# Graph attention and product-key attention on one core: the row tiles of the graph placed inside the first head's steps

## The diff under test

The graph's 26 row tiles leave the prologue, but for three. Row t + 3 is transposed, multiplied, passed through the ELU and normalized within step t of head 0, and VectorE makes the mask and the maximum of row t + 4 first in that step. The leaky maximum is made from a Relu pass of ScalarE and one pass of VectorE over the row, where it was one pass of VectorE over two scaled copies. Rows live in two tiles of their own instead of the gather buffers; the row of `prow` that head 0 gives up holds the Relu. The deviations come from Ln and Exp in place of Sqrt and a reciprocal, with one activation table loaded by hand. The weights Wq and Wo come by DMA head by head instead of all at the start. The order of work in heads 1 to 7 stays.

```diff
-    FIRST = 4
+    AHEAD = 3
+        rows = [row0[:, :], pk[:, :, :, :].rearrange("p a b d -> p (a b d)")[:, 0:NP]]
+        wpk, kpk = pk[0:DK, 0, :, :], pk[0:DK, 1, :, :]
+        hTs = prT[:, :, 0:2 * P]
+        hn = prT[:, :, 2 * P:4 * P].rearrange("p b (q d) -> p b q d", d=D)
+        WTs, wa2 = oT, oS
+        graph_e = prow[:, 1, :]
         @block.sync
+            def load_adj(r, count):
+                adjs = rows[r % 2].bitcast(i32)
+                sp.dma_start(adjs[0:SPLIT, 0:N], adj[r * P:r * P + SPLIT, :]).then_inc(adj_loaded[r % 2], 16)
+                sp.dma_start(adjs[SPLIT:count, 0:N], adj[r * P + SPLIT:r * P + count, :])\
+                    .then_inc(adj_loaded[r % 2], 16)
+            sp.dma_start(wpk, wqpkT.rearrange("s h k c -> k (s h) c")).then_inc(pk_loaded, 16)
+            sp.dma_start(kpk, keysT.rearrange("s h k n -> k (s h) n")).then_inc(pk_loaded, 16)
+            load_adj(0, P)
+            sp.dma_start(wq_now[:, :], Wq[:, 0:D]).then_inc(wq_loaded, 16)
+            sp.dma_start(wo_now[:, :], Wo[0:D, :]).then_inc(wo_loaded, 16)
+            sp.wait_ge(simw_ready, H)
+            load_adj(1, P)
+            for r in range(2, NT):
+                sp.wait_ge(t_ps, row_turn(r - 2, GC - 1) + 1)
+                load_adj(r, P if r < full else REST)
+            for h in range(1, H):
+                sp.wait_ge(q_ps, h * NT)
+                sp.dma_start(wq_now[:, :], Wq[:, h * D:(h + 1) * D]).then_inc(wq_loaded, 16)
+                sp.wait_ge(y_ps, h * NT)
+                sp.dma_start(wo_now[:, :], Wo[h * D:(h + 1) * D, :]).then_inc(wo_loaded, 16)
         @block.tensor
+            def graph_row(r):
+                pe.wait_ge(g_exp, r + 1)
...
+                        one = mm(psO[:, 0:D], prT[:, n % 2, b * P:(b + 1) * P], Whx[:, j, 0:D],
+                                 start=(j == 0), stop=(j == NT - 1))
+                    one.then_inc(pv_done, 1)
+            def turn_norm2(r):
+                pe.wait_ge(norm2_ready, r + 1)
+                pe.wait_ge(norm2T_ready, r)
+                tr(ps_q, hn2[:, r % 2, :], ident[:, :]).then_inc(norm2T_ps, 1)
+                pe.wait_ge(norm2T_ready, r + 1)
+            for r in range(AHEAD):
+                graph_row(r)
+                turn_norm2(r)
+                if r:
+                    pe.wait_ge(sims_ready, r)
+                find_sims(0, r, psY[:, 0:PS * NK])
...
+                def next_sims(t):
+                    pe.wait_ge(sims_ready, h * NT + (t + 3))
+                    pe.wait_ge(s_ready, h * NCH + (chunk_at[t] + 1))
+                    find_sims(h + (t + 3) // NT, (t + 3) % NT, sims_bank(t))
                 for t, there in steps_of(first, last):
                     if there(-3):
                         project(t - 3)
-                    if there(3):
-                        pe.wait_ge(sims_ready, h * NT + (t + 3))
-                        pe.wait_ge(s_ready, h * NCH + (chunk_at[t] + 1))
-                        find_sims(h + (t + 3) // NT, (t + 3) % NT, sims_bank(t))
+                    if there(3) and not first:
+                        next_sims(t)
                     if there(0):
...
+                    if first and t + AHEAD < NT:
+                        graph_row(t + AHEAD)
                     if there(-2):
                         attend(t - 2)
+                    if first and t + AHEAD < NT:
+                        pe.wait_ge(q_ready, t + 1)
+                        turn_norm2(t + AHEAD)
+                    if first:
+                        next_sims(t)
                     if there(0):
                         score(t, there(3))
         @block.scalar
+            nc.scalar.preload_act_table_set("natural_log_exp_and_others")
+            def deviations(n, tiles):
+                act.wait_ge(var_ready, n + 1)
+                nc.scalar.activation(lnv[:, tiles], mv[:, tiles, 1], ACT.Ln, bias=epsc[:, 0:1]).then_inc(lnv_ready, 1)
+                act.wait_ge(lnv_ready, n + 1)
+                nc.scalar.activation(rstd[:, tiles], lnv[:, tiles], ACT.Exp, scale=-0.5).then_inc(rstd_ready, 1)
...
+            def row_relu(r):
+                act.wait_ge(gneg_ready, r)
+                nc.scalar.activation(graph_e[:, 0:N], wh2[:, 0:N], ACT.Relu, bias=Whx[:, r, D:D + 1])\
+                    .then_inc(g_relu, 1)
+            def row_weights(r):
+                act.wait_ge(gneg_ready, r + 1)
+                nc.scalar.activation(rows[r % 2][:, 0:N], rows[r % 2][:, 0:N], ACT.Exp, scale=1.0 - ALPHA,
+                                     bias=gneg[:, r % 2:r % 2 + 1], accum_out=gsum[:, r % 2:r % 2 + 1])\
+                    .then_inc(g_exp, 1)
+                if r + 1 < NT:
+                    row_relu(r + 1)
+            def row_out(r):
+                for c in range(GC):
+                    n = row_turn(r, c)
                     w = min(C, NT - C * c) * P
+                    act.wait_ge(pv_done, n + 1)
+                    act.wait_ge(t_ps, n + 1)
+                    copy(prT[:, n % 2, 0:w], psT[n % 2][:, 0:w]).then_inc(pT_ready, 1)
+                act.wait_ge(grec_ready, r + 1)
+                act.wait_ge(pv_done, row_turn(r, GC - 1) + 3)
+                nc.scalar.activation(hrow[:, r % 2, :], psO[:, 0:D], ACT.Copy, scale=grec[:, r % 2:r % 2 + 1])\
+                    .then_inc(h_ready, 1)
+                act.wait_ge(h_ready, r + 1)
+                nc.scalar.activation(hexp[:, r % 2, :], hrow[:, r % 2, :], ACT.Relu, scale=-1.0)\
+                    .then_inc(h_negative, 1)
+                act.wait_ge(h_negative, r + 1)
+                nc.scalar.activation(hexp[:, r % 2, :], hexp[:, r % 2, :], ACT.Exp, scale=-1.0).then_inc(h_exp, 1)
+            def norm2_out(r):
+                act.wait_ge(norm2T_ps, r + 1)
+                copy(xT[:, r * P:(r + 1) * P], ps_q).then_inc(norm2T_ready, 1)
...
+            row_relu(0)
+            for r in range(AHEAD):
+                row_weights(r)
+                row_out(r)
+                deviations(r + 1, slice(r, r + 1))
+                norm2_out(r)
+                if r >= 1:
+                    weights(r - 1, r - 1)
+                if r >= 2:
+                    act.wait_ge(top_done, r - 1)
+                sims_out(r, r % 2, psY[:, 0:PS * NK])
+            row_weights(AHEAD)
...
+                    def next_sims():
                         act.wait_ge(top_done, h * NT + (t + 2))
                         sims_out(h * NT + (t + 3), 1 - q, sims_bank(t))
+                    if there(3) and not first:
+                        next_sims()
                     if there(0):
                         act.wait_ge(q_ps, h * NT + (t + 1))
                         nc.scalar.activation(qT[:, :], ps_q, ACT.Copy, scale=SCALE).then_inc(q_ready, 1)
-                    if there(2):
+                    if there(2) and not first:
                         weights(h * NT + (t + 2), q)
+                    if first and t + AHEAD < NT:
+                        row_out(t + AHEAD)
+                    if first and t + AHEAD + 1 < NT:
+                        row_weights(t + AHEAD + 1)
...
+                    if first:
+                        weights(t + 2, q)
+                        if t + AHEAD < NT:
+                            deviations(t + AHEAD + 1, slice(t + AHEAD, t + AHEAD + 1))
+                            norm2_out(t + AHEAD)
+                        next_sims()
         @block.vector
+            def row_mask(r):
+                row = rows[r % 2]
+                dve.wait_ge(adj_loaded[r % 2], 32 * (r // 2 + 1))
+                step(v.tensor_scalar(row[:, 0:N], row[:, 0:N].bitcast(i32), 0.0, MASKED, ALU.is_le, ALU.mult))
+                dve.wait_ge(g_relu, r + 1)
+                m = step(v.scalar_tensor_tensor(graph_e[:, 0:N], wh2[:, 0:N], ALPHA / (1.0 - ALPHA), graph_e[:, 0:N],
+                                                ALU.mult, ALU.add))
                 need(m)
+                m = step(v.tensor_tensor_reduce(out=row[:, 0:N], in0=graph_e[:, 0:N], in1=row[:, 0:N],
                                                 scale=1.0, scalar=LOWEST, op0=ALU.add, op1=ALU.max,
+                                                accum_out=row[:, N:N + 1]))
                 need(m)
+                v.tensor_scalar(gneg[:, r % 2:r % 2 + 1], row[:, N:N + 1], ALPHA - 1.0, None, ALU.mult)\
+                    .then_inc(gneg_ready, 1)
+            def row_denominator(r):
+                dve.wait_ge(g_exp, r + 1)
+                v.reciprocal(grec[:, r % 2:r % 2 + 1], gsum[:, r % 2:r % 2 + 1]).then_inc(grec_ready, 1)
+            def row_finish(r, between):
+                dve.wait_ge(h_exp, r + 1)
+                k = step(v.scalar_tensor_tensor(hexp[:, r % 2, :], hexp[:, r % 2, :], -1.0, hrow[:, r % 2, :],
+                                                ALU.add, ALU.max))
+                between(0)
                 need(k)
+                k = step(v.tensor_tensor(xs[:, r, :], xs[:, r, :], hexp[:, r % 2, :], ALU.add))
+                between(1)
```

(150 more changed lines are left out.)

169 lines of the change are left out of this document (45 added, 124 removed).

## The computation

```python
x = x + gnn(layernorm(x), adj, W, a)      # x: 3327 x 128 f32, adj: 3327 x 3327 int32 of 0 and 1
x = x + ffn(layernorm(x))

def gnn(h, adj, W, a):                     # ALPHA = 0.2
    Wh = h @ W
    e = Wh @ a[:128] + (Wh @ a[128:]).T
    e = where(e > 0, e, ALPHA * e)
    attention = softmax(where(adj > 0, e, -9e15), axis=1)
    return elu(attention @ Wh)

def ffn(x):                                # 8 heads of 128, 128 keys per half, 16384 rows per head
    q = (x @ Wq) * 128 ** -0.5
    # per token and head: top 16 of 128 similarities in each of two halves,
    # top 16 of their 256 sums, softmax of those -> kv_scores, ind
    k = sum_16(kv_scores * keys_table[ind]);  v = sum_16(kv_scores * values_table[ind])
    attn = softmax(causal(q @ k.T))
    return (attn @ v) @ Wo
```

## Where the time went without the edit

| | value |
|---|---|
| time, median of 3 | 4600.67 us |
| profiled execution: its time, its span | 4609.11 us, 4607.3 us |
| mean granted TensorE clock | 0.801 of full speed |
| busy share TensorE, weight load | 61%, 45% |
| busy share VectorE | 74% |
| busy share ScalarE | 38% |
| busy share GpSimd | 69% |
| the chain that ended last | GpSimd 58%, issue 21%, VectorE 9%, TensorE 7%, DMA 3% |
| DMA | 106 GB/s over the span |

### Profiler output for the unedited kernel

How to read it: one execution, slowest core, us unless ns; L and a number is a source line. 1 busy time by engine, 2 the same in 40 slices (tenths; PEclk the granted TensorE clock), 3 DMA queues, 4 the chain that set the end, 5 groups by cost and what they waited for, 6 DMA issues and landing times.

```text
span 4607.3 us, 54735 instructions
## 1 busy us (share of the span) xinstructions
PE 2790.9 (61%) x14056; PEld 2084.5 (45%) x14056; DVE 3402.1 (74%) x12220; ACT 1770.9 (38%) x3962; POOL 3162.9 (69%) x3341
## 2 busy tenths in 40 slices
PE   5884356745676366744677356754577356754577
PEld 4773245533455244533455234533455234533455
DVE  5887777877777677876777677777777777777774
ACT  3653234522344234522344233532345224532344
POOL 0005777777777777777777777777777777777774
PEclk9996678966889578977789578966799578977789
DMA  4652333333333333333333333333333333333332
GB/s 112 159 148 64 105 105 105 105 105 105 105 106 106 105 105 106 106 106 105 105 105 106 105 105 106 106 106 105 105 105 106 105 106 106 106 106 108 108 108 68
DMA packets 172648, 489.84 MB, mean 106 GB/s; under 512 B 54797, under 2 KB 61579, under 8 KB 169003
## 3 DMA queue, kind: packets, MB, share of 16 engines
q0 software_dynamic: 159744, 436.42, 32.7%
q1 hardware_dynamic: 12586, 49.92, 4.3%
HBM read 484.42 MB, written 1.70 MB: 106 GB/s over the span
## 4 chain that ended last, share of the span: by engine, by line
POOL 58%; issue 21%; DVE 9%; PE 7%; DMA 3%; ACT 1%; POOLq 0%; SPq 0%; DVEq 0%; ACTq 0%
POOL gath L313 58%; DVE psV L947 3%; DMA gath<-in_kv_table,rowi 2%; DVE rneg L969 2%; PE psO L392 2%; PE psQ L392 2%; PE psT L379 1%; ACT prT L513 1%; DVE part L885 1%; PE psO L456 0%; DVE topi L826 0%; DVE simr L824 0%; DVE top L820 0%; PE psS L477 0%; DVE kvm L947 0%
## 5 line engine op out<-in xcount | busy, mean ns | idle before, releaser
L313 POOL DMA_INDIRECT gath<-in_kv_table,rowi x3328 | 3161.2, 950 | 1396.7 <-issue 997.6
L947 DVE SCALAR_TENSOR_TENSOR psV<-gath,wmix,psV 128x256 f32<-128x256 f32 x2912 | 1391.6, 478 | 678.3 <-DMA gath<-in_kv_table,rowi 660.2
L456 PE MATMUL psO<-val,prT 128*128 128x128 f32 x5616 | 995.7, 337 | 1124.8 <-ACT prT L513 1124.7
L456 PEld LDWEIGHTS psO<-val,prT 128*128 128x128 f32 x5616 | 903.8, 246 | 1194.4 <-ACT prT L513 1194.1
L477 PE MATMUL psS<-keyT,qT 128*128 128x512 f32 (+3 forms) x1568 | 825.1, 676 | 136.0 <-ACT keyT L513 136.0
L513 ACT ACTIVATE prT<-psT 128x512 f32<-128x512 f32 (+3 forms) x966 | 502.5, 547 | 571.2 <-PE psT L439 452.9
L513 ACT ACTIVATE srow<-psS 128x512 f32<-128x512 f32 (+3 forms) x784 | 426.9, 552 | 537.3 <-PE psS L477 448.7
L477 PEld LDWEIGHTS psS<-keyT,qT 128*128 128x128 f32 x1568 | 300.7, 221 | 577.8 <-issue 290.0
L439 PE MATMUL psT<-ident,prow 128*128 128x128 f32 x2808 | 474.5, 304 | 0.0
L591 ACT ACTIVATE fexp<-fin,fneg 128x16 f32<-128x16 f32 x208 | 63.9, 307 | 924.1 <-DVE fneg L857 923.9
L969 DVE TENSOR_REDUCE rneg<-srow 128x1 f32<-128x128 f32 (+12 forms) x208 | 403.8, 1941 | 12.8 <-ACT srow L513 12.8
(11 more groups left out here) (130 smaller groups left out, 3588.2 us busy)
## 6 DMA issues: line engine op xcount, KB each, us to landing
gath<-in_kv_table,rowi POOLq DMA_INDIRECT x3328, 2.7
gath<-in_adj SPq DMA_DIRECT2D x26, 1455.6 KB, 8.4
gath<-in_adj SPq DMA_DIRECT2D x25, 207.9 KB, 9.4
out_x<-xs SPq DMA_DIRECT2D x25, 64.0 KB
wpk<-in_wqpkT SPq DMA_DIRECT2D x1, 512.0 KB, 5.0
kpk<-in_keysT SPq DMA_DIRECT2D x1, 512.0 KB, 6.8
Wqs<-in_Wq SPq DMA_DIRECT2D x1, 512.0 KB, 19.7
Wos<-in_Wo SPq DMA_DIRECT2D x1, 512.0 KB, 20.6
```

The lines of the kernel that those rows point to most:

```text
L313: pool.indirect_dma_start(gath[:, q, k, :], None, kv_table, bass.IndirectOffsetOnAxis(ap=rowi[:, q, k:k + 1], axis=0))\
L456: one = mm(psO[:, 0:D], prT[:, g % 2, b * P:(b + 1) * P], val[:, j, :], start=(j == 0), stop=(j == t % NT))
L947: one = v.scalar_tensor_tensor(dst, gath[:, q, k, :], wmix[:, q, k:k + 1], kv_sum, ALU.mult, ALU.add)
```

## Forecast, written ahead of the run

The prediction took the in-order chain through ScalarE and TensorE to bound head 0's steps that hold a graph row. From 4601 us, less 247 saved, plus 310 lost, it forecast 4664 us, range 4560 to 4730.

## Measured

Change in run time: +0.79%.

The changed kernel takes 4637.44 us (median; 4634.91 to 4641.85) against 4600.56 us for the kernel before on the same chip: ratio 1.0079, 95% interval 1.0062 to 1.0096. It is slower by 37 us, or 0.8%. Its profiled execution spans 4640.0 us, 32.7 us more than before.

The account below looks back on a forecast made before the run.

Parts of the forecast that it names:

- What the move saves: Prologue: with only three serial graph rows ahead of head 0, third-tile gathers start at about 183 us, not 429.53: 247 us saved.
- What bounds the shared steps: Head 0 steps holding a graph row: the in-order chain through ScalarE and TensorE outlasts VectorE's near 26 us a step.
- The rival in which only VectorE's 26 us count: Head 0's shared steps: ScalarE and TensorE overlap well, about 137 us lost, time near 4490 us; chance of any faster result 0.18.
- The average step: Some 21 head 0 steps with a row: 34 us on average, 14 us more each, 294 us lost.
- The small tiles: Head 0's shared steps at small tiles: 26 us a step, the low end of a range up to 41 us.
- The row's own links: ScalarE and TensorE chain in a shared step: a row adds 9.3 us of evictions and 6.2 us of two long passes.
- the loop without the row: Rest of a head 0 step's chain: estimated at 7 us for a small tile and 22 us for tile 21.
- small links: ScalarE and TensorE chain in a shared step: about 3.5 us more that a row adds beside evictions and long passes.
- The step behind the 21: Head 0, step 22: 16 us more lost.
- The activation table: ScalarE: a single activation table, together with the smaller set-up and per-head weight loads, is worth a few us.

## Review

### Why the prediction was right, and which of its terms were off

**What the move saves.** It was said that the graph begins near 70 us, that rows came every 11.1 us there, and that with three rows ahead of head 0 the first gathers of tile 2 would start at 183 us instead of 429.53. They start at 178.41 us: 251 us saved, 247 forecast. That they agree is in part luck. The first mask did start near 70 us (73.16), but the third starts 39 us behind it (at 112.47 us) and not 2 x 11.1 = 22 us, since the finish and the search of the rows before now stand between the masks; and from the third mask to these gathers it takes 66 us, where the kernel before took 84 from its last mask. One is 17 us longer, the other 18 us shorter.

**What bounds the shared steps.** It was said that VectorE alone would make a step of 26 us, but that the chain through ScalarE and TensorE, which take turns in the program's order, would be longer. That was right, and it is the main cause of the measured outcome: the 270 us that the 21 shared steps lose to this chain, and 14 in the step behind them, outweigh the 251 us saved. The 21 steps that hold a row take 690.7 us instead of 421.0, 32.9 us each against 20.05, and VectorE waits in them for 163.6 us for the deviations that ScalarE makes for the row's second normalization. With the Relu pass of ScalarE cut to 128 columns the kernel took 4582.75 us, 55 us less than the changed kernel and less than the kernel before; with VectorE's pass of 3.6 us cut to 128 columns it took 4631.04 us, and the wait for the deviations grew by 64 us for the 70 us of work that was gone. With the mask made late in the step, the same work took 4711.26 us. The rival in which only VectorE's 26 us count would have given 4490 us. VectorE is busy for 24.8 us a step, but its work alone sets the step nowhere: with 3.3 us of its work gone from each, the 21 steps took 691.3 us, and even the first two, where it waits for only 0.2 and 1.0 us, took 48.5 us instead of 48.4.

**The sizes.** The average step was put at 34 us and measured 32.9: 294 us forecast for the 21 steps and 269.6 measured, and these 24 us are most of what the sum was too high (4664 us forecast, 4637 measured, 63 us of loss against 37). The small tiles were set too long (26 us, where the first shared steps took 23.7 and 24.7) and the large too (41 us for tile 21, where the steps for tiles 20 and 21 took 39.3 and 38.0). The row's own links came close: in the step of tile 20 its blocks and its output took 9.8 us and the two long passes 6.0, where 9.3 and 6.2 were forecast. What was too large is the rest, the loop without the row, for which 7 us at a small tile and 22 us at tile 21 were an estimate without a row behind it; with 3.5 us of small links that made 25.5 us at tile 21, and 23.5 us is what the step of tile 20 leaves. The step behind the 21 was put at 16 us more and cost 13.7.

**The activation table.** It was called worth a few us. Against the kernel before, which loads tables 7 times, 6 loads fewer are at most 6 x 1.28 = 8 us; no run measures them apart. In the new order it is worth far more: with square roots and automatic table loads, 55 of them, the kernel took 4713.31 us, 76 us more. A row's deviations now stand in every step's chain, and each change of table with them. The Trainium skill, page "ScalarE: Activation LUTs", section "What ACT_TABLE_LOAD costs", puts a switch at about 1283 ns of load and about 1380 ns of drain. The trace agrees with the load (1283 ns) and not with the drain: an accumulator read of ScalarE ended at 811.45 us, the load followed at 811.46 us and the next ACTIVATE at 812.76 us:

```profile
811.26 0.19 ACT L596 ACTIVATION_READ_ACCUMULATOR fexp<-fin,fneg 128x1 f32 x1
811.46 1.28 ACT L530 ACT_TABLE_LOAD   x1
812.76 0.29 ACT L530 ACTIVATE lnv<-mv,epsc 128x1 f32<-128x1 f32 x1
```

By the page's 2.66 us the 54 extra loads would have been an estimated 144 us; 76 were measured.

**What was not foreseen.** Gathers grew from 948 to 1296 ns in the shared stretch. It cost nothing there: GpSimd waited 151.9 us for VectorE's row numbers anyway, the profile lists no wait of VectorE for a gathered row in this stretch, and with VectorE's middle pass narrowed the gathers fell to 1157 ns and the 21 steps got no shorter.

### What to carry to other kernels

When work is moved from a stage of its own into a pipelined loop, free busy time is not room. Here the busiest engine, VectorE, was busy for 75% of the stretched steps, yet at large tiles VectorE stood for up to 13 us of a step, because ScalarE and TensorE take turns in a fixed order and a result of that chain is needed inside the same step. So follow the chain from one step's last dependent result to the next and add the links, one by one; then shorten or split what stands on it. Here 2.7 us a row off the chain gave 55 us, and 3.3 us a row off the busiest engine gave 6.

### What the runs showed of the hardware

Three gathers of each tile are stretched when they meet VectorE's passes over a row. Gathers and passes of the changed kernel (timeline: start, duration):

```profile
571.40 1.78 POOL L316 DMA_INDIRECT gath<-in_kv_table,rowi  x1 [9.48 <-DVE rowi L883]
573.49 3.23 POOL L316 DMA_INDIRECT gath<-in_kv_table,rowi  x1 [0.30 <-issue]
577.02 3.35 POOL L316 DMA_INDIRECT gath<-in_kv_table,rowi  x1 [0.30 <-issue]
580.68 0.95 POOL L316 DMA_INDIRECT gath<-in_kv_table,rowi  x1 [0.30 <-issue]
```

```profile
570.48 1.89 DVE L766 TENSOR_SCALAR row<-row 128x3327 f32<-128x3327 int32 x1
572.28 3.62 DVE L768 SCALAR_TENSOR_TENSOR prow<-wh,prow 128x3327 f32<-128x3327 f32 x1
575.93 3.62 DVE L771 CUSTOM_DVE_ANT_0 row<-prow,row 128x3327 f32<-128x3327 f32 x1
```

The three passes end at 572.37, 575.90 and 579.55 us, and the three gathers 0.81, 0.82 and 0.82 us behind them. With the middle pass cut to 128 columns (0.28 us) only two gathers are stretched:

```profile
567.64 1.78 POOL L316 DMA_INDIRECT gath<-in_kv_table,rowi  x1 [11.59 <-DVE rowi L883]
569.72 3.56 POOL L316 DMA_INDIRECT gath<-in_kv_table,rowi  x1 [0.30 <-issue]
573.58 0.95 POOL L316 DMA_INDIRECT gath<-in_kv_table,rowi  x1 [0.30 <-issue]
```

The mean in the stretch falls to 1157 ns, while narrow adjacency loads, with 66 GB/s of traffic instead of 114, leave it at 1298 ns. So it is the passes and not the transfers. The Trainium skill, page "GPSIMD Engine Reference", section "Key points", says that GpSimd shares its SBUF interfaces with VectorE and contends with instructions in a two-port mode or with two SBUF inputs. The trace agrees for the two passes with two inputs in SBUF, of 1.09 ns a column. The first pass has one input and takes 0.57 ns a column; that it runs in such a two-port mode is inferred from this rate and not shown otherwise.

In the shared stretch TensorE's granted clock is 0.78 of full speed on average, a mix of its levels of 1.2 and 2.4 GHz, where it was 1.00 in the graph stage of the kernel before and 0.73 in the same steps of its head 0. The row's own products with Wh did not slow down for it: 277 ns each against 278. What slowed down are the sims and the scores, which come behind TensorE's pauses; attend's products took 368 ns against 365. In the step of tile 20 the row's blocks are granted 1.00, and the 8 us behind them, in which ScalarE makes its two long passes and TensorE is busy for 1.1 us, are granted 0.72 (the clock is the third number from the end):

```profile
801.00:810.00 9.00, 8.60 (x78) 8.39 (x76) 8.86 (x44) 4.01 (x8) 6.83 (x8) 1.00 0.45 125
810.00:818.00 8.00, 1.09 (x8) 0.88 (x7) 5.09 (x12) 7.71 (x8) 5.49 (x6) 0.72 0.98 238
```

The scores of 512 columns and the sims of the 21 steps, before and after (kernel before first, 430 to 851 us; then the changed kernel, 177 to 868 us):

```profile
L477 PE MATMUL psS<-keyT,qT 128*128 128x512 f32 x110 | 68.8, 770 | 11.5 <-ACT keyT L513 11.5
L413 PE MATMUL psS<-simw,xT 128*128 128x256 f32 x44 | 15.7, 443 | 0.0
```

```profile
L470 PE MATMUL psS<-keyT,qT 128*128 128x512 f32 x100 | 75.5, 909 | 9.0 <-ACT keyT L515 9.0
L407 PE MATMUL psS<-simw,xT 128*128 128x256 f32 x44 | 25.2, 672 | 8.1 <-ACT xT L515 8.1
```

That is 100 x 139 ns and 44 x 229 ns, 24 us in 21 steps: at most about that much of the 270 us that the steps lose is TensorE's slower matmuls. How much of it stands on the chain no run shows.
